# Moving the end of a half image from steps 38-41 to steps 30-33, and into other PSUM banks

## The edit

`END_AT[0]` goes from step 38 to step 30, and the banks of the first half's end from 6 and 7 to 5 (state) and 3 (chunk output). The waits that guard the banks are changed with it: at step 30 for the last read of the state bank, at step 32 for the last read of bank 3; the projections that use banks 3, 5, 6 and 7 later wait for the end's write-back at their first piece, and for unit 36 at their last.

```diff
-END_AT = (38, 10)
+END_AT = (30, 10)
...
-        B_LAST = ((6, 7), (0, 1))
+        B_LAST = ((5, 3), (0, 1))
...
+                        if j == 0 and again is not None:
+                            pe.wait_ge(out_ready.sem, out_ready.at(n - 1, 2))
                         if j == 2:
                             pe.wait_ge(p1_copied.sem, p1_copied.at(n, K_D2))
                         if j == 3 and again is not None:
-                            pe.wait_ge(out_ready.sem, out_ready.at(n - 1, 2))
+                            pe.wait_ge(scanned.sem, scanned.at(n - 1, 36))
                         project(n, j)
...
                         if first and s == END_AT[0]:
 
-                            pe.wait_ge(row_exp.sem, row_exp.at(b + 1, NRB * NCH))
-                        if s == END_AT[0]:
-                            pe.wait_ge(scanned.sem, scanned.at(b, 36))
+                            pe.wait_ge(yint_ready.sem, yint_ready.at(b + 1, NCH - 1))
+                        if first and s == END_AT[0] + 2:
+
+                            pe.wait_ge(y0_ready.sem, y0_ready.at(b + 1, NCH))
```

## The program it belongs to

```python
x = x + _L0_conv_ref(_gn(x), ...)   # projection, 3x3 depthwise convolution, chunked scan (8 chunks of 128), gate
x = x + _L1_conv_ref(_gn(x), ...)   # projection to x, delta, B, C; selective scan over 1024 tokens; output projection
...
def step(h, inp):                   # the scan of the second block: 192 channels, 16 states
    d_t, x_t, b_t, c_t = inp
    h = jnp.exp(d_t[..., None] * A) * h + (d_t * x_t)[..., None] * b_t[:, None, :]
    y_t = jnp.einsum('bdn,bn->bd', h, c_t)
    return (h, y_t)
...
out = y @ W_out.T + b_out           # the "end": added to the block's input
```

## Where the time went without the edit

| what | value |
|---|---|
| median of 3 runs | 3258.23 us (3257.82 to 3263.6) |
| profiled execution | 3254.59 us, span 3252.9 us |
| VectorE busy | 2718.1 us (84%) |
| TensorE matmul busy | 2584.7 us (79%) |
| ScalarE busy | 1938.4 us (60%) |
| GpSimd busy | 1850.6 us (57%) |
| mean granted TensorE clock | 0.902 |

### One profiled run, no edit

How to read it: one execution, slowest core, us unless ns; L and a number is a source line. 1 busy time by engine, 2 the same in 40 slices (tenths; PEclk the granted TensorE clock), 3 DMA queues, 4 the chain that set the end, 5 groups by cost and what they waited for, 6 DMA issues and landing times. The chain is left out here.

```text
span 3252.9 us, 56149 instructions
## 1 busy us (share of the span) xinstructions
PE 2584.7 (79%) x20064; PEld 1399.1 (43%) x20064; DVE 2718.1 (84%) x4350; ACT 1938.4 (60%) x4169; POOL 1850.6 (57%) x1620
## 2 busy tenths in 40 slices
PE   2778888887888888888888888888788888878843
PEld 1444535354353534436253443635345363544500
DVE  1358979889898988989888898988889888888987
ACT  1647575574747557475764757566475755747442
POOL 2116556565656656566565656556565655656576
PEclk9989989898989989899998988989898998989866
DMA  1123141421414133141423315142331514224131
GB/s 35 44 67 106 50 143 56 132 90 68 121 56 143 56 122 100 51 138 56 131 68 113 95 54 142 44 141 76 96 99 50 159 40 136 86 76 119 40 115 55
DMA packets 107375, 290.30 MB, mean 89 GB/s; under 512 B 26604, under 2 KB 28248, under 8 KB 107096
## 3 DMA queue, kind: packets, MB, share of 16 engines
q1 hardware_dynamic: 107096, 286.70, 29.4%
HBM read 181.83 MB, written 39.85 MB: 68 GB/s over the span
## 5 line engine op out<-in xcount | busy, mean ns | idle before, releaser
L782 POOL TENSOR_TENSOR hc<-hst,bcrep 128x512 f32<-128x512 f32 x768 | 1210.6, 1576 | 726.5 <-DVE hst L1286 706.8
L1273 DVE TENSOR_TENSOR wr<-durep,bcrep 128x512 f32<-128x512 f32 x768 | 514.4, 670 | 5.4 <-DMA bcrep<-bc_rows 5.4
L1286 DVE TENSOR_TENSOR_SCAN hst<-dec,wr 128x512 f32<-128x512 f32 x320 | 494.2, 1544 | 29.5 <-ACT dec L993 17.3
L993 ACT ACTIVATE bank<-durep,aneg 128x512 f32<-128x512 f32 x304 | 209.3, 689 | 451.0 <-DVE hst L1286 400.6
L877 ACT ACTIVATE ssd<-bank,dtx 128x128 f32<-128x128 f32 x1536 | 439.1, 387 | 14.2 <-PE bank L1340 13.7
L993 ACT ACTIVATE dec<-durep,aneg 128x512 f32<-128x512 f32 x464 | 332.5, 729 | 148.1 <-DVE hst L1286 110.0
L1340 PE MATMUL bank<-xna,wt0a 128*128 128x128 f32 (+2 forms) x1024 | 336.2, 423 | 106.3 <-ACT stage L865 54.4
L1286 DVE TENSOR_TENSOR_SCAN hst<-bank,carry,wr 128x512 f32<-128x512 f32 x240 | 307.3, 1280 | 9.3 <-issue 0.4
L1340 PE MATMUL bank<-ssd,wcv 64*32 64x512 f32 (+1 forms) x6144 | 314.7, 553 | 0.0
L1420 PE MATMUL bank<-ident,csum 128*128 128x128 f32 x1536 | 252.4, 289 | 53.9 <-ACT ssd L877 47.7
L1157 DVE TENSOR_TENSOR ssd<-ssd,bank 128x1536 f32<-128x1536 f32 x128 | 224.4, 1753 | 81.7 <-PE bank L1340 59.0
(11 more groups left out here) (194 smaller groups left out, 4739.0 us busy)
## 6 DMA issues: line engine op xcount, KB each, us to landing
durep<-scratch SPq DMA_DIRECT2D x192, 512.0 KB, 3.8
bcrep<-bc_rows SPq DMA_DIRECT2D x128, 512.0 KB, 4.5
ssd<-stage SPq DMA_DIRECT2D x384, 140.4 KB, 2.9
ssd<-bcst SPq DMA_DIRECT2D x128, 74.4 KB, 2.1
xa<-in_x_dram SPq DMA_DIRECT2D x16, 512.0 KB, 3.7
scratch<-u SPq DMA_DIRECT2D x32, 256.0 KB, 2.1
scratch<-delta SPq DMA_DIRECT2D x32, 256.0 KB, 2.5
out_dram<-x1a SPq DMA_DIRECT2D x16, 512.0 KB, 5.0
```

The source lines that it names most:

```text
L782: nc.gpsimd.tensor_tensor(hc[:, i % CRING, :], hst[:, i % HRING, :], bcrep[:, g, 1, :], ALU.mult).then_inc(hc_ready.sem, 1)
L993: nc.scalar.activation(decay_of(i), durep[:, j % SLOTS_DU, 0, :], ACT.Exp, scale=aneg1[:, g * NB + k:g * NB + k + 1]).then_inc(decay_ready ...
L1273: nc.vector.tensor_tensor(wr[:, i % WRING, :], durep[:, j % SLOTS_DU, 1, :], bcrep[:, g, 0, :], ALU.mult).then_inc(w_made.sem, 1)
L1286: nc.vector.tensor_tensor_scan(hst[:, i % HRING, :], decay_of(i), wr[:, i % WRING, :], carry[:, g:g + 1] if hf else 0.0, ALU.mult, ALU.add ...
```

## Measured

Run time stayed within half a per cent, up by 0.27%.

The changed kernel takes 3266.77 us (median of 16 runs, 3261.65 to 3272.47) against 3257.49 us before (16 runs, 3250.03 to 3268.13). The ratio is 1.0027 with a 95% interval of 1.0017 to 1.0036: slower by about 9 us, 0.6 us for each of the 15 images whose end moved beside another image's first block.

The account below looks back on a forecast made before the run. VectorE carries the longest work but waits for a chain through TensorE and ScalarE. Terms of -2.9 - 0.6 + 2.2 + 1.3 - 0.5 gave roughly -0.5, kept as -0.2 us per image, -3 us over 15: 3255 us, range 3232 to 3280.

Parts of the forecast that it names:

- the forecast of no change: Whole kernel: 3255 us, no change that matters; chances faster 0.38, within 0.2% 0.27, slower 0.35.
- The gain in the later steps: Steps 38 to 41: 0.6 us before and 2.9 among projections, 0.5 from warmer group sums, less 2.2 for lower clock.
- The step that failed: Steps 31 to 33: weight products fill TensorE's idle 3.91 us, should keep clock up; ScalarE's order delays VectorE 1.3 us per image.
- The term at the end of the sum: The sum's terms stop at the projections; none is given for the next image's first 20 units.
- the forecast of -0.5 us an image: Per image: -2.9 - 0.6 + 2.2 + 1.3 - 0.5; the later start keeps part, leaving -0.2 us.
- The strongest way to slower: ScalarE's two in-order stalls hold decays and scans back, projections wholly at lower clock: +1.4 us per image, 3279 us; slower 0.35.

## Review

### Why the forecast of no change was wrong

**What was right.** The forecast said that the moved products would leave the projections 3 us less work, that TensorE would then idle 4.2 us and start the projections at the lower clock, and that VectorE would leave the stretch of the moved end later, because ScalarE runs in order. All three are in the trace after: an idle of 4.26 us, a granted clock of 0.61 over the first projection, and a wait before the last gate (VectorE's gate of the first block's last chunk) of 3.45 us on average against 1.95. The gain in the later steps was forecast as 1.8 us an image (2.9 + 0.6 + 0.5 less 2.2) and measured as 1.5.

**The step that failed.** The forecast put the whole price of the new place at 1.3 us: the first weight products fill TensorE's hole and should keep the clock up, and only ScalarE falls behind, by 1.4 us, with its decay and the normalised output behind it. Three things came out otherwise.

- ScalarE's delay was smaller. The normalised output began 0.64 us later, 2.58 us after the scan of unit 31 instead of 1.94, and with the eviction put behind it the 0.64 us came back.
- A term was missing. The end's identity product for the 64 channels stands in TensorE's order in front of the gate's own product. With that one product put behind, the last gate waited 1.25 us in every image, 0.99 us less than in the images of the changed kernel where the clock held.
- The weight products fit, but the clock fell over the gate in 12 of 15 images all the same, in each of two profiles (before the change in all 15). Where it held, the gate's wait was 2.24 us; the mean over all images is 3.45. So 1.2 us of the wait is the clock.

These parts are more than the excess of 1.5 us, since before the change the gate ran at the lower clock in every image and had to wait for 1.95 us even without them. The stretch cost 1.3 to 1.7 us. That the estimate of 1.3 came so near is luck: it was made of other parts.

**The term at the end of the sum.** The sum ended with the projections and put the first 20 units of the next image at nothing, without a reason. They took 0.4 to 0.6 us longer in two profiles of each kernel, which is as much as the whole difference of 0.6 us an image and the largest part of the miss: the forecast of -0.5 us an image (shortened to -0.2 with no row behind it) became 1.3 to 1.7 and 0.4 to 0.6, less 1.5, so +0.4 to +0.6. The loss stands at one wait, VectorE's before the attention product of a chunk: 3.4 us an image in both profiles before, 4.0 and 4.1 after; other waits there gave a little back. In the same steps TensorE ran longer at the lower clock (units 14 to 20: 4.2 and 3.9 us an image before, 4.7 and 5.5 after). Over the eight profiles of this case the two go together, from 3.7 us of lower clock with 3.3 us of wait to 6.6 with 4.8 (correlation 0.98). That the clock is the cause was not shown: nothing was run that changes those steps alone, and why it is low for longer there stays open.

**The strongest way to slower** was that ScalarE's two stalls hold back decays and scans. The stalls came (4.75 us before the first eviction in every image, up to 7.0 before the second), but scans waited for decays 16.9 us in all, against 17.3 before. The harm went through the normalised output, the identity product and the gate, not through the decays.

**The main cause.** The change gives VectorE 1.5 us an image at the group variance and among the projections, and takes 1.3 to 1.7 us of it back before the last gate, because an identity product and an eviction that nobody needs soon were put ahead of work that VectorE waits for. Two reorderings show it: 3247 us with the identity product behind the gate product, 3245 us with the eviction behind the normalised output, 3233 us with both, against 3267 us for the change and 3257 us before. The first of them also kept the clock up over the gate in every image, so order and clock are not wholly apart in it. What tips the balance to 9 us slower, and not to zero, is the 0.4 to 0.6 us in the first 20 units, whose cause stays open.

The Trainium skill, page "PSUM — Partial Sum Buffer", section "Engine vs sequencer instructions", states that ScalarE's queue is strict first in, first out, and that matmuls start and complete in program order. The trace agrees: in the image with the wait of 4.24 us the normalised output, whose factors were ready at 1914.61, began at 1916.68, behind the eviction.

### What to carry to other kernels

Idle time on an engine is not free room: ask whose work comes next in that engine's order and who waits for it, and put a moved piece behind that, not in front of it. Here the same work cost 9 us, or gained 23 us with one product and one eviction a step later in the order of two engines. And follow the sum around the loop into the next image: a loss of 0.4 to 0.6 us an image stood in steps that the change does not touch.

### What the runs showed of the hardware that was not expected

Less work on TensorE did not make it sooner done. With the moved end cut to 1 of 512 columns the mean granted clock fell to 0.888 (0.902 before, 0.901 after), and the last gate waited 2.49 us, against 1.95 with the end at its old place; in one image TensorE idled 3.20 us and then worked for the gate at 0.50 of 2.4 GHz, the lower level of 1.2 GHz. The Trainium skill, page "TensorE: Matmul & The Clock Gate", section "What's actually happening", says that the lower clock is the default and that activity releases it; this run agrees.

The same idle was not always followed by the same clock. In the changed kernel TensorE idled 2.03 us before the last chunk's transposes in every image, the one where the clock then fell (0.58) and the one where it held (1.00) among them; with the identity product behind the gate product the same 2.03 us stood there in every image, and the clock fell over the gate in none. What decides between them was not tested.
